# A causal attention and feed-forward layer on eight cores: projections split in two pieces, their copies moved to VectorE, and a 64-channel state update

## The chip, the cores and the metric

The kernel runs on 8 cores of one Trainium2 chip, all with the same program. Core 4b + r computes the 512 tokens of block r of sequence b (two sequences of 2048 tokens) and reads all tokens ahead of them; cores with an early block get zeros in front, so that every core does the same work on four blocks. Nothing is exchanged between cores. The metric is device microseconds of the slowest core.

## The reference, cut to what matters

```python
x = x + layernorm(attn(layernorm(x)));  x = x + layernorm(ffn(layernorm(x)))
# attn, 16 heads of 16 channels, v = x
q, k = split(x @ W_attn)
y  = softmax(causal(q k^T / 4)) @ v
e  = v[1:] - y[:-1]                               # next token's value minus y
qa = -leaky_relu(-q[1:] / 4, 0.02);  ka = sigmoid(0.02 * (x[:-1] @ W_k2) / 4)
y2 = tril(qa ka^T) @ e                             # a linear recurrence, no softmax
out = (y + y2) @ W_proj
# ffn: (silu(x wg^T) * (x wu^T)) wd^T, hidden 768
```

## The kernel before, in words

**Two rows of work.** The softmax part runs as 156 units. The queries are cut in five stretches (`STRETCH`, L71): three blocks of 512 tokens and the fourth block, the core's own, in two halves of 256. Each stretch has four groups of four heads; group q is stretch q // 4, heads q % 4, and its units u go over the chunks of 128 keys (two chunks in a unit in the last two stretches): 4, 8 and 12 units a group in blocks 0, 1 and 2, then 7 and 8. Units are numbered through (`FIRST`). The stretches begin at units 0, 16, 48, 96 and 124.

**A unit.** TensorE writes scores of two heads at a time into one half of `s_ps` (`scores`, L963), ScalarE takes their exponential into `probs` (`exp`, L549, two instructions a unit), VectorE caps the tiles on the diagonal (`mask`, L753, only the last four units of a group, or all in block 0), and TensorE multiplies with the values two units later (`values`, L976, with `LAG` = 2). A unit's tensor order is: scores of half 0, values of the unit two back, scores of half 1, then steps.

**Steps.** Everything else is a step, placed after a unit by the table in `schedule()` (L95). All engines walk this one table in its order, each doing its own part of a step. Steps of block n, by letter: L is the layernorm of 512 tokens in three parts; X transposes it, two halves; S is one of four projections (s = 0, 2 give k and s = 1, 3 give q, 128 channels each), whose result is cut in an fp16 high and low part and stored for the stacks; F is the projection with `w_k2`, two halves, whose exponential becomes `ka_exp`; R inverts 128 tokens of it; B bounds the scores from the largest parts and writes a flag, on which TensorE and VectorE branch where a block begins. For a group q: T transposes the sums and VectorE divides; G (blocks 0 to 2) or M (own block) adds ka^T e to `state`; A and Y give the local part of the recurrence. K and V do for ka and qa what S does for k and q. P, E, N, U, D, Z are the output projection, layernorms and the feed-forward part, U m being one of six pieces of the hidden layer.

**Banks.** The steps' results go into two banks of `aux` in turn (`bank_of`, `use_of`, L151): a step waits until the bank's step before it has been read. L, R, V, E and Z need none (`BANKLESS`, L145).

**Who does what, before.** After a unit's two exponentials, ScalarE does that unit's steps (`steps`, L564): it copies X (L573), writes the high part of S, K and V (L580, L585), takes the exponential of F (L593), casts N (L597) and takes that of U (L605). VectorE (`split`, L647) then writes the low part (L663), for the queries of the own block also `leak` and `qa_t` (L658, L660), and the largest (`largest`, L645); after S 3 it does `products` (L670). In a unit VectorE does the steps first and the mask behind them (L953 to L956); at u = 2 it copies the sums of the group before (`o_evac`, L746), on which T waits. TensorE's matmuls are L1044 (S), L1052 (F), L1071 (G and M: 128 channels of ka as weights, of which the 64 of the group's heads are used).

## Time and profile before

| what | value |
|---|---|
| three runs | 434.52, 431.58, 430.72 us; median 431.58 |
| the profiled execution | 435.24 us, its slowest core's span 433.3 us |
| spans of the cores | 425.0 to 433.3 us; the slowest is core 4, six others lie at 427.4 to 429.1 |
| mean granted TensorE clock | 0.968 on core 4, 0.977 to 0.988 on the others |
| busy share of core 4's span | TensorE 89%, VectorE 52%, ScalarE 70%, GpSimd 14% |

All rows below are of core 4 in the profiled execution. Its own time is 1.9 us above the span. Times in rows are microseconds from the span's start; the duration of a run of matmuls ends with a modelled drain, so the work in a row is read from the start of one run to the start of the next.

### The profile page before, as it was taken

To read this page: it belongs to the slowest core of one execution; us is meant where nothing else is said; L and a number is where in the kernel's file an instruction comes from. 1 tells how busy PE (TensorE), PEld (TensorE's weight loads), DVE (VectorE), ACT (ScalarE), POOL (GpSimd) and SP (SyncE) were. 2 spreads that over 40 slices of the span, in tenths; PEclk is the share of its full clock that TensorE was granted. 3 is DMA by queue.
4 is the path that set the end of the run, shared out by engine and by line. 5 is a ranking of instruction groups with operands and counts; after the bars stand their busy time and mean duration, and the time that the engine had idled before them with its cause. 6 is when DMAs were issued, how large, how long until landed. Compare 5 with 4: busy or idle time off the path is not lost.

```text
span 433.3 us, 8980 instructions; the slowest of 8 cores (425.0 to 433.3 us)
## 1 busy us (share of the span) xinstructions
PE 386.0 (89%) x3490; PEld 168.7 (39%) x3490; DVE 226.3 (52%) x597; ACT 303.5 (70%) x372; POOL 60.8 (14%) x74
## 2 busy tenths in 40 slices
PE   7777999798989989899998989999999997997982
PEld 2333344222325323233332234554455543545452
DVE  3566376586562496443554223323326687754645
ACT  1136467769776898778989899889886895492041
POOL 6004022220102031000410011010000012100010
PEclk9788899989999999999999999999999998999998
DMA  6678324302180002303303262420100000000000
GB/s 152 112 223 205 113 68 130 88 2 73 44 226 14 13 26 75 104 7 85 86 2 110 80 154 74 129 45 6 40 8 2 8 2 8 2 26 2 0 2 28
DMA packets 35557, 27.85 MB, mean 64 GB/s; under 512 B 10913, under 2 KB 34722, under 8 KB 35490
## 3 DMA queue, kind: packets, MB, share of 16 engines
q1 hardware_dynamic: 35506, 27.19, 23.3%
q8 instruction: 30, 0.49, 0.5%
q14 instruction: 21, 0.17, 0.2%
HBM read 16.69 MB, written 10.49 MB: 63 GB/s over the span
## 4 chain that ended last, share of the span: by engine, by line
PE 65%; ACT 12%; DVE 12%; issue 9%; DMA 2%; DVEq 0%; ACTq 0%; SPq 0%
PE o_ps L989 22%; PE s_ps L972 14%; ACT probs L555 9%; PE aux_ps L1044 8%; PE aux_ps L1052 4%; PE aux_ps L1071 4%; PE s_ps L1184 2%; PE aux_ps L1062 2%; DMA x_block<-in_x 2%; PE aux_ps L1117 2%; PE aux_ps L1126 1%; DVE e_padded L868 1%; PE aux_ps L1094 1%; DVE probs L760 1%; PE aux_ps L1099 1%
## 5 line engine op out<-in xcount | busy, mean ns | idle before, releaser
L555 ACT ACTIVATE probs<-s_ps 128x1024 f32<-128x1024 f32 (+3 forms) x312 | 272.3, 929 | 45.1 <-PE s_ps L972 43.1
L989 PE MATMUL o_ps<-probs,v_and_one 128*32 128x256 f32 (+3 forms) x1728 | 152.0, 449 | 4.0 <-DVE probs L760 2.6
L972 PE MATMUL s_ps<-q_stack,k_stack 52*128 52x256 f16 (+3 forms) x864 | 112.2, 308 | 13.6 <-ACT probs L555 12.4
L972 PEld LDWEIGHTS s_ps<-q_stack,k_stack 52*128 52x128 f16 x864 | 33.1, 93 | 137.6 <-ACT probs L555 96.8
L760 DVE TENSOR_TENSOR probs<-probs,causal 128x256 f32<-128x256 f32 x128 | 54.5, 462 | 24.9 <-ACT probs L555 24.4
L989 PEld LDWEIGHTS o_ps<-probs,v_and_one 128*32 128x32 f32 x1728 | 41.1, 109 | 46.8 <-issue 32.3
L502 POOL TENSOR_TENSOR e_padded<-v_next,y_padded 128x256 f32<-128x256 f32 (+1 forms) x20 | 12.9, 643 | 197.8 <-DVE y_padded L775 181.9
L1044 PE MATMUL aux_ps<-xn_t,w_all 128*128 128x512 f32 x64 | 36.3, 699 | 0.5 <-ACT xn_t L573 0.5
L580 ACT ACTIVATE parts_sb<-aux_ps,part_scale 128x512 f16<-128x512 f32 x16 | 11.0, 688 | 21.2 <-PE aux_ps L1044 21.2
L663 DVE SCALAR_TENSOR_TENSOR parts_sb<-aux_ps,part_scale,parts_sb 128x512 f16<-128x512 f32 x16 | 12.0, 750 | 26.4 <-ACT parts_sb L580 26.2
L905 DVE RECIPROCAL ka_exp<-ka_exp 128x256 f32<-128x256 f32 x12 | 20.3, 1725 | 4.5 <-issue 4.5
L493 POOL TENSOR_SCALAR ka_tokens<-ka_exp,valid 128x256 f32<-128x256 f32 x16 | 14.9, 934 | 49.2 <-DVE ka_exp L905 29.9
L751 DVE COPY o_t<-o_ps 128x512 f32<-128x512 f32 (+1 forms) x20 | 11.6, 578 | 15.3 <-PE o_ps L989 11.3
L1071 PE MATMUL aux_ps<-e_padded,ka_tokens 128*128 128x64 f32 x128 | 18.4, 282 | 0.0
L1044 PEld LDWEIGHTS aux_ps<-xn_t,w_all 128*128 128x128 f32 x64 | 12.4, 214 | 14.1 <-issue 12.5
L1071 PEld LDWEIGHTS aux_ps<-e_padded,ka_tokens 128*128 128x128 f32 x128 | 15.9, 191 | 3.6 <-issue 3.2
L1052 PE MATMUL aux_ps<-w_all,xn_t 128*128 128x256 f32 x64 | 17.2, 418 | 0.0
L918 DVE SCALAR_TENSOR_TENSOR local_products<-aux_ps,qa_unscale,before 128x512 f32<-128x512 f32 x16 | 12.0, 748 | 9.9 <-PE aux_ps L1085 9.6
L481 POOL TENSOR_SCALAR ka_exp<-ka_exp 128x512 f32<-128x512 f32 x6 | 9.2, 1534 | 53.4 <-ACT ka_exp L593 53.4
L1062 PE MATMUL aux_ps<-ident_f,o_t 128*128 128x128 f32 x64 | 11.2, 287 | 5.4 <-DVE o_t L751 5.4
L597 ACT CAST x1n_t_hi<-aux_ps 128x512 f16<-128x512 f32 x2 | 1.2, 582 | 20.7 <-PE aux_ps L1109 20.7
L767 DVE TENSOR_SCALAR inv_sum<-aux_ps 128x16 f32<-128x16 f32 (+1 forms) x20 | 3.4, 168 | 20.7 <-PE aux_ps L1062 20.5
(130 smaller groups left out, 335.2 us busy)
## 6 DMA issues: line engine op xcount, KB each, us to landing
parts_dram<-parts_sb SPq DMA_DIRECT2D x20, 256.0 KB, 2.2
k_stack<-parts_dram SPq DMA_DIRECT2D x16, 192.0 KB, 3.5
q_stack<-parts_dram SPq DMA_DIRECT2D x16, 192.0 KB, 3.7
parts_dram<-parts_sb SPq DMA_DIRECT2D x20, 128.0 KB, 1.9
x_block<-in_x SPq DMA_DIRECT2D x4, 512.0 KB, 7.2
xn_dram<-xn_block SPq DMA_DIRECT2D x4, 512.0 KB, 5.0
v_next<-xn_dram SPq DMA_DIRECT2D x12, 128.0 KB, 2.7
ka_stack<-parts_dram SPq DMA_DIRECT2D x4, 192.0 KB, 3.6
```

Of the source, the lines that this page charges most:

```text
L493: nc.gpsimd.tensor_scalar(kan[:, n % 2, i], kex[:, i], valid[:, tile:tile + 1], None, ALU.mult).then_inc(kan_ready, 1)
L502: nc.gpsimd.tensor_tensor(e[:, 0:k, :, 0:D], vnext[:, q % 2, 0:k].rearrange("p i (j d) -> p i j d", d=D), y[:, 0:k, :, 0:D], ALU.subtract) ...
L555: nc.scalar.activation(pr[:, unit % PRING, half, :, t0:t1], s_ps[:, 2 * half:2 * half + 2, t0:t1], ACT.Exp, scale=exp_scale).then_inc(prob ...
L663: last = nc.vector.scalar_tensor_tensor(hi_lo[:, s, 1], src, scale, hi_lo[:, s, 0], ALU.mult, ALU.subtract).then_inc(lo_ready, 1)
L760: nc.vector.tensor_tensor(tile, tile, causal[:].unsqueeze(1).to_broadcast([P, 2, P]), ALU.min).then_inc(masked, 1)
L905: nc.vector.reciprocal(kex[:, i], kex[:, i]).then_inc(inverse_ready, 1)
L972: last = nc.tensor.matmul(s_ps[:, 2 * half + odd, at + t0:at + LEN[q]], ks[of, pair, chunk * P:(chunk + 1) * P], qs[of, pair, OFF[q] + t0: ...
L989: last = nc.tensor.matmul(o_ps[PAD * j:PAD * (j + 1), q % 2, t0:LEN[q]], va[:, chunk, v0:v0 + PAD], pr[:, unit % PRING, j // 2, j % 2, at ...
L1044: last = nc.tensor.matmul(bank, w[:, k, c0:c0 + P], xt[:, k], start=(k == 0), stop=(k == KT - 1))
L1052: last = nc.tensor.matmul(bank[:, i * C:(i + 1) * C], xt[:, k, tok], w[:, k, 0:C], start=(k == 0), stop=(k == KT - 1))
L1062: last = nc.tensor.transpose(bank[:, i * P:(i + 1) * P], ot[:, i * P:(i + 1) * P], idf[:])
L1071: last = nc.tensor.matmul(bank[:, r * CG:(r + 1) * CG], kan[:, n % 2, c0 + c, m * P:(m + 1) * P], e[:, c, :, 0:D], start=(c == 0), stop=(c ...
```

## The change

- The table: S and F of blocks 1 to 3 get two entries each, a small letter (s, f) for the first piece and the capital for the second. For S the pieces are the two halves of the contraction (k = 0 and k = 1, accumulated in one bank); for F they are the two tiles of 128 tokens. The pieces stand in two units, away from those with T and G. F of block 1 moves from units 6 and 8 (groups 1 and 2) to the first units of group 4; R, L, X, B move with them.
- VectorE copies X and writes the high part of S for blocks 1 to 3, and of K; GpSimd writes the high part of V.
- ScalarE does what is left of its steps (F, N, U and block 0's) half a unit later: behind the first exponential of the next unit.
- G and M use only the 64 channels of the group's heads as weights, written to their 64 partitions of the bank with a tile position; `state` is cleared once and updated in 64 partitions.

```diff
@@ schedule() @@
-    add(q, [(u, "R", (1, u)) for u in range(TPB)])
+    add(q, [(0, "f", (1, 0)), (1, "F", (1, 0)), (2, "f", (1, 1)), (4, "F", (1, 1))] + [(4 + i, "R", (1, i)) for i in range(TPB)])
...
-    add(q + 1, [(0, "S", (3, 0)), (1, "S", (3, 1)), (4, "S", (3, 2)), (5, "S", (3, 3))])
+    add(q + 1, [(0, "X", (3, 1)), (1, "s", (3, 0)), (2, "S", (3, 0)), (4, "s", (3, 1)), (5, "S", (3, 1)), (7, "s", (3, 2)), (8, "S", (3, 2)), (9, "s", (3, 3)), (10, "S", (3, 3))])
...
-BANKLESS = ("L", "R", "V", "E", "Z")
+BANKLESS = ("L", "R", "V", "E", "Z", "s", "f")
@@ ScalarE, exp() @@
                         nc.scalar.activation(pr[:, unit % PRING, half, :, t0:t1], s_ps[:, 2 * half:2 * half + 2, t0:t1], ACT.Exp, scale=exp_scale).then_inc(probs_ready, 1)
+                        if half == 0 and unit:
+                            steps(unit - 1)
@@ ScalarE, steps() @@
                         if name == "X":
                             n, k = args
+                            if n:
+                                continue
...
-                        elif name in ("S", "K"):
...
+                        elif name == "S":
+
+                            n, s = args
+                            if n:
+                                continue
...
-                        elif name == "V":
-                            m, = args
-                            act.wait_ge(qa_ready, m + 1)
-                            act.wait_ge(stored[2 * m + Q], 2 * 16 * NQ)
-                            nc.scalar.activation(hi_lo[:, 2 * m + Q, 0], qat[:, m], ACT.Copy, scale=scale_of(Q)).then_inc(hi_ready, 1)
@@ GpSimd @@
+                def high_of_qa(m):
+
+                    pool.wait_ge(lo_ready, 4 * NQ + 2 * m + 1)
+                    pool.wait_ge(qa_ready, m + 1)
+                    pool.wait_ge(stored[2 * m + Q], 2 * 16 * NQ)
+                    nc.gpsimd.tensor_scalar(hi_lo[:, 2 * m + Q, 0], qat[:, m], scale_of(Q), None, ALU.mult).then_inc(hi_ready, 1)
@@ VectorE, split() @@
-                    dve.wait_ge(hi_ready, i + 1)
+                    scale = KA_UNIT if name == "K" else scale_of(s % 2)
+                    if n and name != "V":
+                        dve.wait_ge(stored[s], 2 * 16 * n)
+                        nc.vector.tensor_scalar(hi_lo[:, s, 0], src, scale, None, ALU.mult).then_inc(hi_ready, 1)
                     if n == OWN and s % 2 == Q:
...
+                    dve.wait_ge(hi_ready, i + 1)
@@ VectorE, added() and, alike, chunk_states() @@
-                        nc.vector.tensor_tensor(run[:, g], run[:, g], bank[:, 0:CG], ALU.add).then_inc(done, 1)
+                        nc.vector.tensor_tensor(run[half_of(q), g], run[half_of(q), g], bank[half_of(q), 0:CG], ALU.add).then_inc(done, 1)
@@ VectorE, step() @@
+                    elif name == "X" and args[0]:
+                        bank, done, use = taken(name, *args)
+                        nc.vector.tensor_copy(xt[:, args[1]], bank).then_inc(done, 1)
@@ TensorE @@
+                def projection(bank, n, s, ks):
...
+                        last = nc.tensor.matmul(bank, w[:, k, c0:c0 + P], xt[:, k], start=(k == 0), stop=(k == KT - 1), skip_group_check=True)
...
+                def tokens(bank, n, c, tiles):
...
+                    if name == "s":
+                        projection(bank, *args, [0])
+                        return
+                    if name == "f":
+                        tokens(bank, *args, [0])
+                        return
...
-                                last = nc.tensor.matmul(bank[:, r * CG:(r + 1) * CG], kan[:, n % 2, c0 + c, m * P:(m + 1) * P], e[:, c, :, 0:D],
-                                                        start=(c == 0), stop=(c == chunks - 1))
+                                last = nc.tensor.matmul(bank[half_of(q), r * CG:(r + 1) * CG], kan[:, n % 2, c0 + c, q % NG * CG:(q % NG + 1) * CG], e[:, c, :, 0:D],
+                                                        start=(c == 0), stop=(c == chunks - 1), tile_position=(0, q % 2 * CG), skip_group_check=True)
```

VectorE in the second half of group 9 and at the start of group 10, before. In the names, `parts_sb` is the high or low part, `peak` the largest, `probs<-probs,causal` a mask (two to a unit).

```order
L658 TENSOR_SCALAR q_leak<-aux_ps 128x512
L660 SCALAR_TENSOR_TENSOR qa_t<-aux_ps,q_leak 128x512
L663 SCALAR_TENSOR_TENSOR parts_sb<-aux_ps,part_scale,parts_sb 128x512
L645 TENSOR_REDUCE peak<-parts_sb 128x1
L674 TENSOR_TENSOR peak_so_far<-peak_so_far,peak 128x4
L679 TENSOR_TENSOR peak_prod<-peak_so_far 128x2
L783 TENSOR_TENSOR state<-state,aux_ps 128x64
L760 TENSOR_TENSOR probs<-probs,causal 128x2x128 x8
L751 COPY o_t<-o_ps 128x512
```

The same place now:

```order
L779 TENSOR_TENSOR probs<-probs,causal 128x2x128 x4
L675 TENSOR_SCALAR parts_sb<-aux_ps,part_scale 128x512
L677 TENSOR_SCALAR q_leak<-aux_ps 128x512
L679 SCALAR_TENSOR_TENSOR qa_t<-aux_ps,q_leak 128x512
L682 SCALAR_TENSOR_TENSOR parts_sb<-aux_ps,part_scale,parts_sb 128x512
L661 TENSOR_REDUCE peak<-parts_sb 128x1
L693 TENSOR_TENSOR peak_so_far<-peak_so_far,peak 128x4
L698 TENSOR_TENSOR peak_prod<-peak_so_far 128x2
L779 TENSOR_TENSOR probs<-probs,causal 128x2x128 x4
L770 COPY o_t<-o_ps 128x512
```

The last projection of the own block, with one more instruction, has moved from ahead of all four units with masks to between the masks of the second and the third of them.

VectorE at the start of block 1 (group 4), before and then now; `ka_exp<-ka_exp` is R, `o_t` is what T3 waits for:

```order
L905 RECIPROCAL ka_exp<-ka_exp 128x256 x2
L781 COPY state<-aux_ps 128x64
L751 COPY o_t<-o_ps 128x512
L905 RECIPROCAL ka_exp<-ka_exp 128x256 x2
L767 TENSOR_SCALAR inv_sum<-aux_ps 128x16
```

```order
L800 COPY state<-aux_ps 64x64
L770 COPY o_t<-o_ps 128x512
L786 TENSOR_SCALAR inv_sum<-aux_ps 128x16
L788 RECIPROCAL inv_sum<-inv_sum 128x16
L794 TENSOR_TENSOR y_padded<-aux_ps,inv_sum 128x16x16
L928 RECIPROCAL ka_exp<-ka_exp 128x256
L779 TENSOR_TENSOR probs<-probs,causal 128x2x128 x2
L928 RECIPROCAL ka_exp<-ka_exp 128x256
```

R has moved from ahead of the copy that T3 waits for to the four units with masks, one ahead of each pair of masks.

ScalarE around the cast N and the first pieces U of the hidden layer, before and then now:

```order
L555 ACTIVATE probs<-s_ps 128x1024 x88
L597 CAST x1n_t_hi<-aux_ps 128x512
L555 ACTIVATE probs<-s_ps 128x1024 x2
L605 ACTIVATE y_padded<-aux_ps 128x256
L555 ACTIVATE probs<-s_ps 128x1024 x2
```

```order
L572 ACTIVATE probs<-s_ps 128x1024 x89
L613 CAST x1n_t_hi<-aux_ps 128x512
L572 ACTIVATE probs<-s_ps 128x1024 x2
L621 ACTIVATE y_padded<-aux_ps 128x256
L572 ACTIVATE probs<-s_ps 128x1024 x2
```

Each step of ScalarE stands one exponential later (88 became 89), and the next ones keep their distance.

## Rows read from the trace of the kernel before

**Rows 1.** Busy time by stage (blocks 0, 1, 2, own halves); columns as named.
```profile
core 4: us, PE busy (x) PEld busy (x) DVE busy (x) ACT busy (x) POOL busy (x), PEclk, DMA share, GB/s
37.70:77.10 39.40, 37.11 (x246) 15.34 (x246) 22.98 (x55) 25.60 (x41) 6.92 (x7) 0.91 0.42 118
77.10:150.10 73.00, 66.53 (x490) 24.10 (x489) 40.80 (x97) 56.02 (x72) 11.71 (x12) 0.98 0.24 66
150.10:249.20 99.10, 92.07 (x680) 29.66 (x678) 50.25 (x105) 88.31 (x109) 14.30 (x15) 1.00 0.22 64
249.20:309.70 60.50, 57.46 (x809) 28.49 (x810) 18.53 (x54) 53.70 (x57) 6.39 (x7) 1.00 0.27 73
309.70:394.20 84.50, 79.29 (x1016) 41.28 (x1008) 51.20 (x140) 64.91 (x72) 8.30 (x16) 0.98 0.05 12
```

**Rows 2.** Who waited for whom: total us, times, longest; TensorE for exponentials.
```profile
PE s_ps L972 <- ACT probs L555: 12.4, 35, 1.0
```

**Rows 3.** Groups by shape: busy us, mean ns | idle before, releaser; full exponentials.
```profile
L555 ACT ACTIVATE probs<-s_ps 128x1024 f32<-128x1024 f32 x240 | 232.6, 1027 | 31.8 <-PE s_ps L972 30.5
```

**Rows 4.** Timeline of TensorE in a unit with a projection: start, us, what.
```profile
117.57 1.06 PE L989 MATMUL o_ps<-probs,v_and_one 128*32 128x512 f32 x8
118.57 0.39 PE L972 MATMUL s_ps<-q_stack,k_stack 52*128 52x512 f16 x2
118.89 1.98 PE L1044 MATMUL aux_ps<-xn_t,w_all 128*128 128x512 f32 x4
...
120.80 0.39 PE L972 MATMUL s_ps<-q_stack,k_stack 52*128 52x512 f16 x2
```

**Rows 5.** Timeline, the state update (G8) and, below, the 32-column matmuls of Y13.
```profile
192.06 0.97 PEld L1071 LDWEIGHTS aux_ps<-e_padded,ka_tokens 128*128 128x128 f32 x8 [0.23 <-issue]
193.09 0.10 PEld L972 LDWEIGHTS s_ps<-q_stack,k_stack 52*128 52x128 f16 x2
...
291.01 0.65 PE L1099 MATMUL aux_ps<-local_products,e_padded 128*32 128x128 f32 x16
```

**Rows 6.** Timeline at the start of block 1: R on VectorE, T3 on TensorE.
```profile
82.76 3.37 DVE L905 RECIPROCAL ka_exp<-ka_exp 128x256 f32<-128x256 f32 x2 [3.73 <-issue]
86.94 0.63 PE L1062 MATMUL aux_ps<-ident_f,o_t 128*128 128x128 f32 x4 [2.81 <-DVE o_t L751]
```

**Rows 7.** Busy time in the stretch behind that wait, columns as in rows 1.
```profile
88.00:91.70 3.70, 3.70 (x20) 0.33 (x12) 3.63 (x7) 2.68 (x3) 2.46 (x3) 0.54 0.00 0
```

**Rows 8.** Timeline of VectorE behind S(1,2) in block 0.
```profile
54.32 0.75 DVE L663 SCALAR_TENSOR_TENSOR parts_sb<-aux_ps,part_scale,parts_sb 128x512 f16<-128x512 f32 x1 [0.87 <-ACT parts_sb L580]
55.21 0.69 DVE L645 TENSOR_REDUCE peak<-parts_sb 128x1 f32<-128x512 f16 x1
55.82 0.75 DVE L760 TENSOR_TENSOR probs<-probs,causal 128x256 f32<-128x256 f32 x2
```

**Rows 9.** Timeline of VectorE behind a query projection of the own block, S(3,1).
```profile
179.10 0.69 DVE L658 TENSOR_SCALAR q_leak<-aux_ps 128x512 f32<-128x512 f32 x1 [1.32 <-ACT parts_sb L580]
179.83 0.69 DVE L660 SCALAR_TENSOR_TENSOR qa_t<-aux_ps,q_leak 128x512 f32<-128x512 f32 x1
180.44 0.74 DVE L663 SCALAR_TENSOR_TENSOR parts_sb<-aux_ps,part_scale,parts_sb 128x512 f16<-128x512 f32 x1
181.32 0.69 DVE L645 TENSOR_REDUCE peak<-parts_sb 128x1 f32<-128x512 f16 x1
```

**Rows 10.** Timeline of VectorE: first and last instructions of a layernorm (L, block 2).
```profile
96.48 1.40 DVE L175 BATCH_NORM_STATS2 st<-x_block 128x6 f32<-128x256 f32 x4
...
101.21 1.38 DVE L637 TENSOR_SCALAR xn_block<-x_block,mv 128x256 f32<-128x256 f32 x4
```

**Rows 11.** Timeline of U 3, from TensorE to ScalarE, VectorE and U 4.
```profile
360.24 0.28 PE L1117 MATMUL aux_ps<-x1n_t_hi,w_gate_sb 128*128 128x256 f16 x1 [0.76 <-DVE w_int L872]
361.32 0.39 ACT L605 ACTIVATE e_padded<-aux_ps 128x256 f32<-128x256 f32 x1 [0.77 <-PE aux_ps L1117]
361.81 0.29 DVE L866 TENSOR_SCALAR e_padded<-e_padded 128x256 f32<-128x256 f32 x1 [0.75 <-ACT e_padded L605]
...
364.87 0.40 PE L1117 MATMUL aux_ps<-x1n_t_hi,w_gate_sb 128*128 128x256 f16 x1 [1.57 <-DVE w_int L872]
```

More of the change, by code:

```diff
@@ L539, in _ @@
                             valid_features(*args)
+                        elif name == "V":
+                            high_of_qa(*args)
                         elif name == "T":
@@ L616, in _ @@
                         exp(q, u)
-                        steps(FIRST[q] + u)
+                steps(ALL - 1)
                 steps(ALL)
@@ L794, in chunk_states @@
                     nc.vector.tensor_tensor(gm[:, 0, :, 0:D], heads(run[:, g]), mine, ALU.mult).then_inc(gm_chain, 1)
-                    last = nc.vector.tensor_tensor(gm[:, 1, :, 0:D], heads(bank[:, 0:CG]), heads(run[:, g]), ALU.add).then_inc(gm_sums, 1)
+                    of = half_of(q)
+                    nc.vector.tensor_tensor(gm[of, 1, :, 0:D], heads(bank[of, 0:CG]), heads(run[of, g]), ALU.add).then_inc(gm_sums, 1)
                     dve.wait_ge(gm_sums, i + 1)
                     if q < GROUPS - NG:
-                        nc.vector.tensor_tensor(run[:, g], run[:, g], bank[:, CG:2 * CG], ALU.add).then_inc(done, 1)
+                        nc.vector.tensor_tensor(run[of, g], run[of, g], bank[of, CG:2 * CG], ALU.add).then_inc(done, 1)
                     else:
@@ L1035, in step @@
                     elif name == "S":
[L1036 to L1052 removed]
+                        last = projection(bank, *args, range(KT) if args[0] == 0 else [1])
+                    elif name == "F":
+                        last = tokens(bank, *args, range(2) if args[0] == 0 else [1])
                     elif name == "B":
```

72 lines of the change are left out of this document (35 added, 37 removed).

## The prediction

> **What bounds the kernel now.** I read the spans of the cores first, then the busy time by stage [rows 1], the waits [rows 2], and last the timeline where TensorE stands still. By stage, TensorE is idle 2.3, 6.5, 7.0, 3.0 and 5.2 us, 24.0 of 356.5 us: a stage's length less its PE column. The reader is to see that TensorE's queue sets the time nearly everywhere. A full unit costs it 0.32 for scores, 1.00 for values and 0.32 for scores again, 1.64 us, and a projection 1.91 more, from start to start [rows 4]. ScalarE's 240 full exponentials are busy 232.6 us [rows 3], 1.94 for the two of a unit; so in a unit without a step ScalarE is the slower by up to 0.3, and in a unit with one TensorE is. ScalarE is idle 28 of 172 us in blocks 1 and 2 [rows 1] and waits mostly for scores [rows 3]. A change in this kernel therefore gains by TensorE's work or by TensorE's idle time, and a faster ScalarE gains almost nothing by itself.
>
> **Part by part.** Splitting S and F leaves TensorE's work the same: 1.91 us become two pieces of 0.95. Moving F of block 1 takes 3.8 us from block 0 and adds them to block 1. Neither is a gain where TensorE is the bound.
>
> *State update.* G is eight passes in 1.03 us, 0.129 each (192.06 to 193.09), with 128 columns of weights and only 64 moving; Y's passes with 32 columns of weights take 0.65 / 16 = 0.04 [rows 5]. G and M are 64 matmuls of two passes, 128 passes. The price of 64 columns is not in the trace. Bounds: no gain, or 128 x (0.129 - 0.04) = 11.4 us. A straight line between the two rows gives 0.07; but Y's sixteen passes go round four tiles and G's all go to one, so I stay nearer to the row of G and take 0.082: **-6.0**. The Trainium skill (TensorE: Matmul & The Clock Gate, LDWEIGHTS) says that a weight load takes its number of columns over 1.2, in ns: an estimate of 107 ns before and 53 after, which would make this term -6.9. The same page (Part 3, The mechanism) speaks against it: loads overlap running matmuls only where the row group differs, and here all passes share one; by that each pass would be load plus stream, an estimate of 107 ns, and the term -2.8. The trace's 0.129 us a pass lies between.
>
> *The wait at T3.* VectorE reaches block 1 after 3.73 us at the branch, then does two R ahead of the copy that T3 needs; TensorE stands 2.81 us [rows 6], and right behind it the granted clock in 88.0 to 91.7 is 0.54 [rows 7], the 1.2 GHz level for 3.4 us, which costs 1.7 us of work at 2.4 GHz. Now the copy is first after the branch and T3 comes later, behind two pieces of F. Both go: **-4.5**. If the clock falls anyhow it is -2.8.
>
> *Small idle.* Of the 15.8 us in the first three stages, 2.8 is T3's; 12.4 in the whole span is scores waiting for exponentials, in 35 places of at most 1.0 [rows 2]. Pieces now stand in units that ScalarE bounded (groups 4, 8 and the end of 9), and ScalarE's copies of X, K and V no longer stand ahead of exponentials. I count just under half of the other 13 us as filled: **-6.3** (ends -2 and -10).
>
> *VectorE ahead of the masks.* This is the cost. VectorE does a unit's steps and then its mask, and TensorE's values two units later wait for the mask. Behind S, VectorE now does high part 0.73 (as the like L658 to L660), low part 0.89, largest 0.61, two masks 0.75 [rows 8, 9]: about 3.1 us with the signal. Before, TensorE had another whole projection of 1.91 between S and the values that need the mask; now it has a piece of 0.95 or none. So where S stands in one of the units with masks:
> - block 0, four times: TensorE gets there 2.4 to 3.0 us after S, waits 0.6 to 0.9; the last S has `products` and B one unit behind, which waits 0.9 and then 0.5. Sum 3.7, less 0.6 because the half-clock stretch there slows TensorE too: 3.1.
> - S(2,2) and S(3,2): 0.9 and 0.4.
> - S(3,3) at unit 10 of group 9: 0.73 + 0.73 + 0.61 + 0.88 + 0.61 [rows 9] + 0.4 for `products` + masks 0.75 + 0.1 = 4.8 us, and TensorE needs the mask after 1.1 + 0.3 = 1.4: a wait of **3.4**. Before, this S stood at unit 5, without masks.
> - R one by one ahead of masks: an R and a mask pair are 1.68 + 0.75 = 2.4 us [rows 6, 8] against units of 2.6, 2.1, 1.4 and 1.1 in TensorE's queue. In group 4 VectorE ends the last mask 10.9 us after unit 4 begins and TensorE wants the last mask after 8.9; most of that lies beside the three layernorm units that ScalarE bounds, leaving 1.1. In group 10, 1.5.
> - L of block 3 at units 8 to 10 of group 8: 4.1 us for its first two parts (4.7 from start to start, less 0.6 for a copy of `o_t` between) and 1.4 for the third [rows 10], with 2.2 of masks between. X3 must wait for the last: 2.3 in sum.
> - f(2,1) and f(3,1) go to the bank of the first half, which ScalarE now reads half a unit later: 0.4 each, 0.8.
>
> Sum **+13.5** (ends +5, if upstream waits shade one another, and +18).
>
> *ScalarE's steps half a unit later.* For the pieces U this is on the path: U 3 starts on TensorE at 360.24, ScalarE takes it at 361.32, VectorE at 361.81, and U 4 waits on TensorE until VectorE is done, 364.87 [rows 11]. Now an exponential comes in between, which itself waits for scores issued behind U: 0.32 + 0.1 + 0.9 = 1.3 us. U 3, 4 and 5 are such a closed loop (4.0), the first U pays once (1.3, partly in VectorE's slack of 0.4), and the cast N delays U 0 by 1.0. Sum 6 with little slack; I take **+5.5** (ends +1, if the first units' idle time takes it in, and +8, if all six pay).
>
> *The clock.* A wait of 2.8 us was followed by the low level. The new one of 3.4 is as long. One more fall is 1.7; I put half of it in: **+0.9**. V on GpSimd is hidden: its next step there is two units off.
>
> **Sum.** -6.0 - 4.5 - 6.3 + 13.5 + 5.5 + 0.9 = +3.1 us. The profiled execution goes from 435.2 to 438.3; it stood 3.7 above the median of the runs, so the median goes from 431.6 to **434.7**, 0.7% slower, which I call no change: about 1% is what a measurement can tell.
>
> **Rivals.**
> *The masks are in time (faster).* VectorE is busy about half the time in blocks 1 and 2, and my walk counts its delays one after another. If the lateness falls beside units that ScalarE bounds, as most of group 4's does, a third of it is left: 4.5 in place of 13.5, and no fall of the clock. For it: in block 2 VectorE is busy 50 of 99 us [rows 1]. Against it: S(3,3) is arithmetic on rows and alone 3.4. -6.0 - 4.5 - 6.3 + 4.5 + 5.5 = -6.8: 424.8.
> *The low clock follows each long wait (slower).* Places: group 4, the turn from group 9 to 10, and the loop of U, where by the walk above TensorE idles some 8 of 22 us. For it: rows 7 after rows 6. Against it: the last stage, which holds the loop, was at 0.98 before [rows 1] in spite of 5 us idle. Three falls instead of a half, 4.2, with the U price at 8: +9.8, so 441. It decides against the forecast once two falls come on the slowest core.
> *The update does not get cheaper (the change does not do what it says).* All passes of G load the same tile in turn; if the pitch stays at 0.129 [rows 5], the -6.0 is gone: +9.1, 440.7. The page's rule on overlap above points this way.
>
> **How the numbers follow.** Forecast 0.45, faster rival 0.19, clock rival 0.21, update rival 0.15. The two slower ones give 0.36. The range for 8 in 10 reaches down past the 1% bound into the faster case, 427.0, and up to the slower two, 440.5; it leaves out the far end of each. Faster by over 1% is below 427.3, slower above 435.9: 0.19, 0.45 and 0.36.
>
> **What would show it.** In the changed profile: the state update's eight passes in 0.65 us instead of 1.03; no wait of T3 on `o_t`; a wait of TensorE's values on VectorE's mask of 3 to 4 us at the start of group 10, and shorter ones in block 0; ScalarE's U step 1.3 us later behind U and VectorE idle that much more ahead of it; the stages of rows 1 at about 37, 70, 103, 59 and 90 us. I am wrong if the waits on masks sum to under 5 us, or if the last stage does not grow by over 3.

## The result and the profile after

The changed kernel takes 445.85 us in the median of four runs (444.22 to 449.05), the kernel before 431.34 (430.72 to 434.52) beside it: a ratio of 1.0335, 95% interval 1.0266 to 1.0404. It is slower, by more than any case of the prediction gave, and outside its range.

The busy time by stage of the slowest core, the stages cut as in [rows 1]:

```profile
core 6: us, PE busy (x) PEld busy (x) DVE busy (x) ACT busy (x) POOL busy (x), PEclk, DMA share, GB/s
32.80:71.90 39.10, 33.64 (x234) 11.79 (x230) 27.32 (x64) 21.60 (x32) 3.22 (x4) 0.91 0.51 140
71.90:142.30 70.40, 66.00 (x490) 21.49 (x490) 42.67 (x103) 53.52 (x66) 11.98 (x12) 0.98 0.26 69
142.30:253.70 111.40, 100.89 (x696) 31.68 (x694) 54.25 (x113) 85.42 (x101) 21.66 (x19) 0.94 0.20 57
253.70:313.80 60.10, 56.08 (x807) 27.07 (x808) 18.65 (x54) 53.44 (x57) 6.39 (x7) 1.00 0.29 74
313.80:403.40 89.60, 78.96 (x1017) 40.38 (x1008) 51.38 (x140) 64.44 (x72) 8.30 (x16) 0.98 0.05 11
```

Forecast were 37, 70, 103, 59 and 90. Four of the five stages are within 2.1 us of it. Block 2 is 8.4 too long, and its row tells two things: TensorE is idle 10.5 us there where it was idle 7.0, and it is busy 8.8 us longer, though only some 3 us of work (3.8 of F and about 1 for pieces, less 1.7 for the cheaper update) were moved in or added. The rest of the longer busy time goes with the PEclk column, 0.94 for 1.00. In the last stage TensorE's idle time went from 5.2 to 10.6 us.

The waits of TensorE on the same core (us in total, times, longest):

```profile
PE o_ps L1012 <- DVE probs L779: 15.5, 16, 3.5
PE s_ps L995 <- ACT probs L572: 6.0, 20, 0.5
PE aux_ps L1151 <- DVE w_int L892: 4.9, 4, 2.9
```

and two of the same rows of the kernel before, core 4:

```profile
PE o_ps L989 <- DVE probs L760: 2.6, 3, 1.3
PE aux_ps L1117 <- DVE w_int L872: 2.3, 2, 1.6
```

The waits on masks were 2.6 us in all in the kernel before and are 15.5. The waits for exponentials fell from 12.4 [rows 2] to 6.0. The waits of the pieces U (`w_int`) were 2.3 and are 4.9.

The longest new wait, at the turn from group 9 to 10, on TensorE's timeline (start, us, what, idle before):

```profile
200.06 0.45 PE L995 MATMUL s_ps<-q_stack,k_stack 52*128 52x128 f16 x4
203.99 1.08 PE L1012 MATMUL o_ps<-probs,v_and_one 128*32 128x256 f32 x8 [3.49 <-DVE probs L779]
205.01 0.61 PE L995 MATMUL s_ps<-q_stack,k_stack 52*128 52x512 f16 x2
205.54 2.07 PE L1062 MATMUL aux_ps<-w_all,xn_t 128*128 128x256 f32 x4
```

and what VectorE did meanwhile:

```profile
199.22 0.75 DVE L675 TENSOR_SCALAR parts_sb<-aux_ps,part_scale 128x512 f16<-128x512 f32 x1 [1.85 <-PE aux_ps L1053]
199.88 0.68 DVE L677 TENSOR_SCALAR q_leak<-aux_ps 128x512 f32<-128x512 f32 x1
200.60 0.69 DVE L679 SCALAR_TENSOR_TENSOR qa_t<-aux_ps,q_leak 128x512 f32<-128x512 f32 x1
201.21 0.74 DVE L682 SCALAR_TENSOR_TENSOR parts_sb<-aux_ps,part_scale,parts_sb 128x512 f16<-128x512 f32 x1
202.09 0.69 DVE L661 TENSOR_REDUCE peak<-parts_sb 128x1 f32<-128x512 f16 x1
...
203.09 1.42 DVE L779 TENSOR_TENSOR probs<-probs,causal 128x256 f32<-128x256 f32 x4
```

This is the S(3,3) of the prediction, step for step. What follows it is not. The four matmuls of a piece of F take 2.07 us behind it instead of about 1.06, and the stretches around the wait read:

```profile
199.20:202.20 3.00, 1.30 (x14) 0.28 (x13) 2.80 (x5) 1.68 (x3) 0.00 (x0) 1.00 0.22 49
202.20:209.00 6.80, 5.01 (x26) 1.92 (x26) 2.44 (x8) 1.83 (x2) 0.00 (x0) 0.51 0.84 229
```

The clock is granted in full up to 202.2, while TensorE stands, and at 0.51, the 1.2 GHz level, for 6.8 us from there. A stretch of that kind stands at this place on all eight cores, and another at 165 to 169 us on seven, at the turn from group 8 to 9. The kernel before has none in block 2 on any core. In stretches that begin between 28 and 415 us a core spent 10.7 us at the half clock in the kernel before, mean of eight, and 19.6 in the changed one.

The state update is as cheap as forecast, 187.55 to 188.16, 0.61 us where it was 1.03 [rows 5]:

```profile
187.55 0.68 PE L1105 MATMUL aux_ps<-e_padded,ka_tokens 128*64 128x64 f32 x8
188.16 0.39 PE L995 MATMUL s_ps<-q_stack,k_stack 52*128 52x512 f16 x2
```

And a piece of a projection costs more than half of it, 177.23 to 178.29, 1.06 us, where a whole one takes 1.91 [rows 4]:

```profile
177.23 1.13 PE L1053 MATMUL aux_ps<-xn_t,w_all 128*128 128x512 f32 x2
178.29 0.39 PE L995 MATMUL s_ps<-q_stack,k_stack 52*128 52x512 f16 x2
```

### The profile page after: what moved, and what is told of

It reads as the page before. It is cut to its first block, busy times and chain, and to the rows that moved or that the text cites. A ratio compares the mean times of both kernels' runs of the same rounds, so it can differ in the third digit from the quotient of the medians.

```text
span 443.1 us, 8986 instructions; the slowest of 8 cores (438.1 to 443.1 us)
## 1 busy us (share of the span) xinstructions
PE 384.8 (87%) x3490; PEld 159.9 (36%) x3490; DVE 236.1 (53%) x617; ACT 293.5 (66%) x350; POOL 65.5 (15%) x77
## 4 chain that ended last, share of the span: by engine, by line
PE 58%; DVE 19%; issue 9%; ACT 7%; DMA 5%; POOL 1%; SPq 0%; DVEq 0%; ACTq 0%; POOLq 0%
PE o_ps L1012 20%; PE s_ps L995 14%; PE aux_ps L1053 6%; ACT probs L572 5%; DVE probs L779 3%; DVE ka_exp L928 3%; DMA w_all<-in_w_k 3%; PE aux_ps L1062 3%; PE s_ps L1218 2%; PE aux_ps L1096 2%; PE aux_ps L1105 2%; PE aux_ps L1151 2%; DVE parts_sb L682 1%; PE aux_ps L1160 1%; DMA q_stack<-parts_dram 1%
## 5 line engine op out<-in xcount | busy, mean ns | idle before, releaser
L572 ACT ACTIVATE probs<-s_ps 128x1024 f32<-128x1024 f32 (+3 forms) x312 | 274.3, 927 | 92.6 <-PE s_ps L995 90.2
L1012 PE MATMUL o_ps<-probs,v_and_one 128*32 128x256 f32 (+3 forms) x1728 | 154.2, 455 | 15.8 <-DVE probs L779 15.5
L995 PE MATMUL s_ps<-q_stack,k_stack 52*128 52x256 f16 (+3 forms) x864 | 115.5, 313 | 9.1 <-ACT probs L572 6.0
L779 DVE TENSOR_TENSOR probs<-probs,causal 128x256 f32<-128x256 f32 x128 | 49.8, 433 | 9.8 <-ACT probs L572 9.4
L1053 PE MATMUL aux_ps<-xn_t,w_all 128*128 128x512 f32 x64 | 35.0, 642 | 0.0
L675 DVE TENSOR_SCALAR parts_sb<-aux_ps,part_scale 128x512 f16<-128x512 f32 x12 | 9.0, 751 | 28.8 <-PE aux_ps L1053 28.8
L498 POOL TENSOR_SCALAR ka_tokens<-ka_exp,valid 128x256 f32<-128x256 f32 x16 | 16.2, 1018 | 23.2 <-ACT ka_exp L609 14.6
L1062 PEld LDWEIGHTS aux_ps<-w_all,xn_t 128*128 128x128 f32 x64 | 11.6, 197 | 5.1 <-issue 2.4
L1053 PEld LDWEIGHTS aux_ps<-xn_t,w_all 128*128 128x128 f32 x64 | 10.1, 192 | 7.9 <-issue 5.5
L1151 PE MATMUL aux_ps<-x1n_t_hi,w_gate_sb 128*128 128x256 f16 x24 | 6.0, 276 | 7.9 <-DVE w_int L892 4.9
```

The source lines that it names most:

```text
L498: nc.gpsimd.tensor_scalar(kan[:, n % 2, i], kex[:, i], valid[:, tile:tile + 1], None, ALU.mult).then_inc(kan_ready, 1)
L572: nc.scalar.activation(pr[:, unit % PRING, half, :, t0:t1], s_ps[:, 2 * half:2 * half + 2, t0:t1], ACT.Exp, scale=exp_scale).then_inc(prob ...
L779: nc.vector.tensor_tensor(tile, tile, causal[:].unsqueeze(1).to_broadcast([P, 2, P]), ALU.min).then_inc(masked, 1)
L995: last = nc.tensor.matmul(s_ps[:, 2 * half + odd, at + t0:at + LEN[q]], ks[of, pair, chunk * P:(chunk + 1) * P], qs[of, pair, OFF[q] + t0: ...
L1012: last = nc.tensor.matmul(o_ps[PAD * j:PAD * (j + 1), q % 2, t0:LEN[q]], va[:, chunk, v0:v0 + PAD], pr[:, unit % PRING, j // 2, j % 2, at ...
L1053: last = nc.tensor.matmul(bank, w[:, k, c0:c0 + P], xt[:, k], start=(k == 0), stop=(k == KT - 1), skip_group_check=True)
```

## The experiments

All were compared with the kernel before on the same chip. The table has the median time, the ratio to the kernel before with its 95% interval, and the five stages of rows 1. A stage here is the median over the eight cores, from the first exponential of its first unit to that of the next stage, so these are a little other than the rows of one core. F of a block moves 3.8 us from one stage to the next where the order of the changed kernel is used: F(1) out of block 0 into block 1, F(2) out of block 1 into block 2.

| kernel | us | ratio (interval) | block 0 | block 1 | block 2 | own 1 | own 2 |
|---|---|---|---|---|---|---|---|
| before | 431.3 | 1 | 39.4 | 73.4 | 99.1 | 60.5 | 83.2 |
| changed | 445.9 | 1.034 (1.027 to 1.040) | 38.0 | 70.3 | 109.9 | 59.1 | 89.1 |
| e1_masks_first | 443.3 | 1.026 (1.020 to 1.032) | 34.5 | 71.0 | 111.3 | 59.1 | 89.4 |
| e2_scalar_old | 434.4 | 1.006 (1.004 to 1.009) | 38.0 | 70.2 | 106.5 | 59.1 | 82.9 |
| e3_whole | 450.0 | 1.043 (1.038 to 1.049) | 43.4 | 70.4 | 111.1 | 59.1 | 90.2 |
| e4_state_only | 427.2 | 0.986 (0.981 to 0.992) | 37.8 | 71.8 | 97.4 | 59.1 | 84.2 |
| e5_half_later_only | 447.7 | 1.036 (1.027 to 1.044) | 40.3 | 77.2 | 99.6 | 60.5 | 89.4 |
| e6_scalar_copies | 438.6 | 1.014 (1.007 to 1.022) | 38.7 | 70.4 | 109.2 | 59.1 | 84.1 |
| e7_state_masks | 426.2 | 0.987 (0.981 to 0.993) | 36.8 | 71.7 | 97.4 | 59.1 | 84.9 |
| e9_delay | 439.4 | 1.015 (1.009 to 1.022) | 38.8 | 73.6 | 106.1 | 60.5 | 83.2 |
| e10_delay_short | 434.0 | 1.000 (0.997 to 1.004) | 38.0 | 73.2 | 100.1 | 60.5 | 83.6 |
| e11_vector_copies | 423.2 | 0.976 (0.971 to 0.982) | 36.3 | 71.8 | 95.7 | 59.1 | 83.7 |
| e12_mixed | 425.6 | 0.980 (0.974 to 0.986) | 34.5 | 76.6 | 95.7 | 59.1 | 83.7 |
| e13_norm_later | 429.0 | 0.994 (0.991 to 0.996) | 34.5 | 80.2 | 95.7 | 59.1 | 83.7 |

The kernel before had medians of 431.3 to 433.6 us beside them; the highest, 433.55, belongs to e10, e11 and e12, so those are to be read by their ratio. Counts of cores whose clock fell are each from one profiled execution of a kernel.

### VectorE's masks ahead of its steps (e1_masks_first)

```diff
-                        for name, args in steps_after(FIRST[q] + u):
-                            step(name, args)
                         if PACK[q] * u >= DIAG[q]:
                             mask(q, u)
+                        for name, args in steps_after(FIRST[q] + u):
+                            step(name, args)
```

> The changed kernel, with one thing other: in a unit that has both, VectorE does the mask ahead of the unit's steps. Theory A (the loss comes from TensorE's waits for masks and from the half clock that follows the long ones in block 2): the waits of o_ps on probs (15.5 us in sum after) fall to under 5, the low-clock stretches at about 168 and 202 us go, and the time falls by 9 to 15 us against the changed kernel, to 431 to 437; the stage of block 2 falls from 111 to about 101. Rival B (the clock falls there whatever VectorE does, or the masks only hide another wait, of TensorE on the split ahead of G, Y and B): the time falls by under 5 us, to 441 or more, and low-clock stretches stay near 168 and 202.

The time fell by 2.6 us only. Block 0 gained 3.5, so that much of the mask waits there was real. The 3.5 us wait at the turn from group 9 to 10 shrank to 1.2, and the half-clock stretch at 199 to 203 us went on all eight cores; that part of theory A held. Still block 2 lost 1.4. Its waits on masks fell from 7.4 us to 2.8 (core 1), but others came up, here on that core in block 2:

```profile
PE aux_ps L1082 <- DVE xn_block L653: 3.2, 1, 3.2
...
PE o_ps L1012 <- DVE probs L779: 2.8, 3, 1.2
PE aux_ps L1111 <- POOL ka_tokens L498: 2.0, 1, 2.0
```

The layernorm of block 3, now behind the masks, is what X3 waits for, 3.2 us, and a half-clock stretch stands there (162 to 170 us) on all eight cores, as one stood by the mask's wait. Another begins at 224 to 231 us on all eight, by the 2.0 us wait for GpSimd's `ka_tokens`. Over a core the half clock comes to 23.9 us, more than the 19.6 of the changed kernel. As I read it, VectorE had more to do in those units than fits, and the order among its work only chooses who is late. By the time rival B is nearer.

### ScalarE's steps back at their place (e2_scalar_old)

```diff
                         nc.scalar.activation(pr[...], s_ps[...], ACT.Exp, scale=exp_scale).then_inc(probs_ready, 1)
-                        if half == 0 and unit:
-                            steps(unit - 1)
...
                         exp(q, u)
-                steps(ALL - 1)
+                        steps(FIRST[q] + u)
```

> The changed kernel, with ScalarE's steps back behind both exponentials of their unit. Theory (the later step lengthens the closed loop of U and nothing else): the last stage falls from 89.6 to about 84, the other stages stay within 1.5 us, in all -5 to -7 against the changed kernel, to 439 to 441. Rival (the half unit's delay pays for itself in blocks 0 to 3, since exponentials no longer stand behind F, B and N): the last stage gains the same but the others lose 2 to 4, in all -1 to -3.

It gave back 11.5 us, twice what was expected. The last stage gave 6.2, as priced. Block 2 gave 3.4, of which the prediction had 0.8, for f(2,1) and f(3,1). The matmul that waits at the end of group 8, in the changed kernel and then in this one, both on core 6:

```profile
167.02 0.85 PE L1012 MATMUL o_ps<-probs,v_and_one 128*32 128x384 f32 x8 [1.60 <-DVE probs L779]
167.80 0.23 PE L995 MATMUL s_ps<-q_stack,k_stack 52*128 52x128 f16 x2
168.32 1.08 PE L1082 MATMUL aux_ps<-ident_f,xn_block 128*128 128x128 f32 x4 [0.28 <-DVE xn_block L653]
```

```profile
163.67 0.85 PE L1010 MATMUL o_ps<-probs,v_and_one 128*32 128x384 f32 x8 [1.17 <-DVE probs L777]
164.46 0.23 PE L993 MATMUL s_ps<-q_stack,k_stack 52*128 52x128 f16 x2
164.97 0.63 PE L1080 MATMUL aux_ps<-ident_f,xn_block 128*128 128x128 f32 x4 [0.28 <-DVE xn_block L651]
```

Read the four transposes of the last line: 1.08 us at the half clock, 0.63 at the full one. Half a unit more at F, and with it at R and the masks behind R, is 0.4 us more of wait, and there the clock fell on seven cores of eight in the changed kernel and on none here. The fall at the turn from group 9 to 10 stays, on all eight cores. In sum a core is at the half clock for 10.7 us in e2, as in the kernel before, and for 19.6 in the changed kernel: all of the change's extra half clock goes with this one edit, in the last stage too, where six cores fell and two do here. The later read of F costs directly too: units 0 to 5 of group 8, where f(2,1) waits for the bank, took 14.6 us and take 14.1, and those of group 10 the same. By place, in medians of the cores: 6.2 us in the loop of U, 0.8 at the two groups with f, 2.0 in the three units at the turn from group 8 to 9, 0.5 behind the turn from group 9 to 10, and 1.8 that no core's median stage shows.

### Projections in one piece (e3_whole)

```diff
                     if name == "s":
-                        projection(bank, *args, [0])
                         return
...
-                        last = projection(bank, *args, range(KT) if args[0] == 0 else [1])
+                        last = projection(bank, *args, range(KT))
```

(and the same for the token projections)

> The changed kernel, with each projection of blocks 2 to 4 in one piece at the place of its second half. Theory C (cutting a projection in two costs about 0.1 us a piece and fills next to nothing): -1 to -4 us against the changed kernel. Rival D (pieces fill time in which TensorE would wait for exponentials, 0.3 us a unit): +2 to +6. Waits on masks should get shorter where a whole projection again lies between S and the values that need the mask, some 0.95 us each at 12 places, which adds to C.

Slower by 4.1 us in the time and by 5.4 in block 0, so rival D by its range. A piece costs its 0.1 us, but block 0 takes 43.4 us for 38.0. With nothing of the projection in the first of the two units TensorE comes to the values sooner and stands longer for the mask. The waits on masks were expected to get shorter and got longer; core 1 of e3, where the changed kernel's core 1 has 15.2:

```profile
PE o_ps L1012 <- DVE probs L779: 18.7, 15, 3.5
```

In block 0 they are 5.4 us for 3.1, with waits of 1.4, 1.5 and 2.3, and a core's half clock there is 10.6 us in the mean of eight for 3.8. The waits for exponentials, which rival D named, rose by 2.5 us in all. So the split does more good here than its 0.1 us a piece costs.

### The state update alone (e4_state_only)

```diff
-  last = nc.tensor.matmul(bank[:, r * CG:(r + 1) * CG], kan[..., m * P:(m + 1) * P], e[:, c, :, 0:D], ...)
+  last = nc.tensor.matmul(bank[half_of(q), r * CG:(r + 1) * CG], kan[..., q % NG * CG:(q % NG + 1) * CG], e[:, c, :, 0:D],
+                          ..., tile_position=(0, q % 2 * CG), skip_group_check=True)
```

(with `run` cleared at the start and VectorE's additions on 64 partitions, as in the change)

> The kernel before, with the state update of 64 channels alone. Theory (128 passes at 0.077 us in place of 0.129, all of it in TensorE's queue): -6.6 us at most against the kernel before, -4 to -7 measured (424 to 427). Rival (the updates lie beside units that ScalarE bounds, so that little of it reaches the end): -1 to -3.

4.6 us faster. The first four stages give 1.6, 1.6, 1.7 and 1.4, together 6.3, the expected price. The last gives nothing and takes 1.0: the unit with Y17 takes 6.47 us instead of 5.20, and a half-clock stretch begins at 350 to 361 us on seven cores where the kernel before has one at 360 to 365 on three. That a cheaper update leaves TensorE idle for longer there, beside ScalarE and VectorE, is my reading of it and is not shown: in other kernels with the cheaper update and ScalarE's steps at their old place seven cores (e6), five (e7), three (e11, e12), two (e2) and one (e13) have such a stretch, and in e9 and e10, whose last stage is that of the kernel before, one and two.

### ScalarE half a unit later, alone (e5_half_later_only)

The kernel before with the two edits of e2 the other way round.

> The kernel before, with ScalarE's steps half a unit later and nothing else. Undoing this part of the changed kernel gave back 11.5 us, of them 6.2 in the last stage, 3.3 in block 2, and the rest in no stage's median. Theory A (the half unit costs the loop of U its 6 us anywhere, and the other 5 only where late masks and full queues stand behind it): +6 to +8 against the kernel before, 437 to 440, with the last stage 6 longer and the other four within 1 each. Rival B (it costs its whole 11 on its own, since each projection of blocks 1 to 3, whose copies are ScalarE's in this kernel, comes half a unit later too): +10 or more, 442 or above, with blocks 0 to 3 longer by 4 or more in sum.

Rival B by the time, 16.3 us, more than the whole change loses. By place it is another thing than either: 0.9, 3.8, 0.5, 0 and 6.2 us. The 3.8 of block 1 is one event. TensorE and VectorE in group 6 of core 0:

```profile
124.77 0.28 PE L974 MATMUL s_ps<-q_stack,k_stack 52*128 52x256 f16 x2 [0.36 <-ACT probs L555]
127.34 1.93 PE L991 MATMUL o_ps<-probs,v_and_one 128*32 128x512 f32 x8 [2.29 <-DVE probs L762]
```

```profile
123.20 0.75 DVE L665 SCALAR_TENSOR_TENSOR parts_sb<-aux_ps,part_scale,parts_sb 128x512 f16<-128x512 f32 x1 [2.41 <-ACT parts_sb L582]
124.10 0.69 DVE L647 TENSOR_REDUCE peak<-parts_sb 128x1 f32<-128x512 f16 x1
...
125.92 1.95 DVE L762 TENSOR_TENSOR probs<-probs,causal 128x256 f32<-128x256 f32 x4
```

ScalarE's high part of S(2,3) is half a unit late, VectorE stands 2.41 us for it with a mask behind, and TensorE stands 2.29 for the mask. The matmuls of values behind that take 1.93 us instead of 1.06, the half clock, on seven cores of eight. In the changed kernel this S is spread out and its copy is VectorE's, so that event is not there; it has its own at other places. The rest of the 16.3, some 5 us, is in no stage's median: the slowest core of an execution adds what falls on it.

### The copies back on ScalarE (e6_scalar_copies)

Kernel e2 with the high parts and X's copies of the changed places on ScalarE, V too, as in the kernel before.

> The changed kernel with ScalarE's steps at their old place and, in addition, the copies of X, S, K and V back on ScalarE. Its neighbour, with the old place alone, takes 434.4. Theory A (a copy on VectorE stands ahead of a mask, 0.73 us each, that TensorE then waits for): the waits on masks fall from 15 us to about 10 and the time by 2 to 5, to 430 to 432. Rival B (ScalarE's copies, 14 to 16 of 0.73 and 0.88 us, stand ahead of exponentials and cost as much as they save): 433 to 436. Rival C (ScalarE was the engine short of time, as the change assumes): 437 or more.

4.2 us slower than e2: rival C. The waits on masks stayed at 14.8 us (14.5 in e2, both on core 1); the likely reason, not tested, is that VectorE waits for ScalarE's copy as long as it would copy itself. Moving them to VectorE is a gain.

### Masks first in the old order (e7_state_masks)

Kernel e4 with the edit of e1.

> The kernel before with the state update of 64 channels and, in a unit that has both, VectorE's mask ahead of the unit's steps. Its neighbour, with the update alone, takes 427.2. Theory (in the order of before, few masks are late: the long wait in groups 0 to 3 is of S(1,2) and S(1,3)): -1 to -3 against its neighbour, 424 to 426, all of it in block 0. Rival (the steps put behind the masks are late for TensorE instead, as X3's layernorm was in the changed kernel, 3.2 us): +1 to +5, 428 to 432.

1.0 us faster in the medians, 1.0 in block 0 and within 0.7 elsewhere. The ratios of the two overlap, so this edit is worth little in the old order; the size is at the theory's low end.

### One wait of VectorE's making, long and short (e9_delay, e10_delay_short)

```diff
+                        if (q, u) == (9, 10):
+                            for k in range(9):
+                                if k:
+                                    dve.wait_ge(idle_chain, k)
+                                nc.vector.memset(leak[:], 0.0).then_inc(idle_chain, 1)
                         if PACK[q] * u >= DIAG[q]:
                             mask(q, u)
```

(three instead of nine in the second)

> The kernel before, with nine writes of a spare tile (about 0.5 us each, some 5 us in all) on VectorE ahead of the last but one mask pair of group 9, so that TensorE stands about 3.5 us for it at the start of group 10, as it does in the changed kernel, where the clock fell at that place on all eight cores. Theory A (the wait brings the fall): every core shows a low-clock stretch of 3.4 to 6.8 us that begins within 4 us of the end of the wait, and block 2 grows by 5 to 7 us: 3.5 of wait and 1.7 to 3.4 of slower work. Rival B (the falls in the changed kernel come from its other, shorter waits too, and one wait alone brings none): no fall there on most cores, block 2 longer by 3 to 4.

> The kernel before, with three writes of the spare tile on VectorE ahead of the same mask pair of group 9, in place of nine. Nine made TensorE wait 4.9 us, so three leave a wait of about 1.4 to 1.7 (six steps of 0.58 less), and the price of nine was 7.0 us of stage time in block 2: 4.9 of wait and the rest slower work in 6.8 us at half clock. Theory A (any wait of that kind that is as long as the 1.6 us one in group 8 of the changed kernel, behind which six of eight cores fell, brings the fall): low-clock stretches right behind it on most cores, block 2 longer by 3.0 to 4.5 us. Rival B (short waits cost themselves alone, and the fall in group 8 had other causes, such as the thin units ahead of it): no fall on most cores, block 2 longer by 1.2 to 1.8.

The long one, on core 1, the wait and the stretch behind it:

```profile
201.17 1.08 PE L995 MATMUL o_ps<-probs,v_and_one 128*32 128x256 f32 x8 [4.91 <-DVE probs L761]
```

```profile
core 1: us, PE busy (x) PEld busy (x) DVE busy (x) ACT busy (x) POOL busy (x), PEclk, DMA share, GB/s
197.50:204.30 6.80, 3.13 (x14) 1.65 (x15) 3.50 (x9) 1.02 (x1) 0.00 (x0) 0.51 0.86 227
```

All eight cores have 6.8 us of half clock there, beginning at 197 to 203, still within the wait. The wait was 4.9 us for the 3.5 aimed at, and block 2 grew by 7.0: 4.9 of wait and 2.1 of slower work. Theory A.

The short one is a wait of 1.0 us, less than the 1.4 to 1.7 expected, and the clock behind it is whole:

```profile
core 1: us, PE busy (x) PEld busy (x) DVE busy (x) ACT busy (x) POOL busy (x), PEclk, DMA share, GB/s
196.00:200.00 4.00, 4.00 (x28) 2.02 (x26) 0.66 (x2) 3.44 (x5) 2.56 (x2) 1.00 0.65 167
200.00:205.00 5.00, 5.00 (x40) 1.31 (x38) 3.21 (x8) 4.73 (x6) 1.24 (x3) 1.00 0.00 2
```

No core fell there, block 2 grew by 1.0, the wait itself, and the time did not change measurably. Since the wait stayed below the 1.6 us that theory A speaks of, this decides nothing between A and B for a wait of that length. At this place the long wait cost 7.0 us for a length of 4.9, about one and a half times, and the short one its length.

### The copies on VectorE in the old order (e11_vector_copies)

Kernel e7 with the changed kernel's copies: X, S and K of blocks 2 to 4 on VectorE, V on GpSimd. Projections are whole and every step stands where it stood before.

> The kernel before with the state update of 64 channels, masks first, and the copies of X, S and K of blocks 2 to 4 on VectorE (V on GpSimd), projections whole and at their old places. Its neighbour without the moved copies takes 426.2. Theory A (in the old order projections stand in units without late masks, so a copy on VectorE is hidden and ScalarE's relief fills its 0.7 to 0.9 us ahead of an exponential): -1 to -4, 422 to 425. Rival B (TensorE bounds those units and its next need is VectorE's chain of high part, low part and largest, 0.73 longer by S): +1 to +4, 427 to 430. In the order of the changed kernel the copies on VectorE gained 4.2 us against ScalarE's.

Theory A. Against the kernel before the ratio is 0.976, and e7's was 0.987; block 2 gives 1.7 us more and the last stage 1.2. It is the fastest kernel of the study by its ratio, faster than the kernel before and the changed one; its interval overlaps that of e12.

### The new order for groups 0 to 4 alone (e12_mixed, e13_norm_later)

```diff
+    add(0, [(0, "X", (1, 0)), (1, "X", (1, 1))])
+    add(0, [(2 + 2 * i + k, "sS"[k], (1, i)) for i in range(4) for k in range(2)] + [(10, "B", (1,))])
+    q = NG
+    add(q, [(0, "f", (1, 0)), (1, "F", (1, 0)), (2, "f", (1, 1)), (4, "F", (1, 1))] + [(4 + i, "R", (1, i)) for i in range(TPB)])
```

and in the second also

```diff
-    add(q + 1, [(u, "L", (2, u)) for u in range(3)] + [(3 + k, "X", (2, k)) for k in range(KT)])
+    add(q + 1, [(2 + u, "L", (2, u)) for u in range(3)] + [(5 + k, "X", (2, k)) for k in range(KT)])
```

> The last kernel (64 channels, masks first, copies on VectorE, ScalarE's steps at the old place) with, in groups 0 to 4 alone, the changed kernel's order: block 2's projections (n = 1) in pieces, F and R of that block in group 4. Theory A (the new order is good where it takes T3's wait away and leaves block 0's masks in time, and bad in groups 8 and 9 alone): -2 to -4 against the last kernel, with the low-clock stretch at 77 to 83 us gone and the stages of blocks 0 and 1 at 34.5 and 74 or less. Rival B (pieces cost 0.1 us each and the units' idle time was small): 0 to +2.

> The last kernel but for block 2's layernorm (n = 2) two units later in group 5 (units 2 to 4) and its X at units 5 and 6. In the last kernel unit 3 of that group took 5.8 us where the kernel before takes 2.5, with a wait of X for the layernorm of 2.2 us and a fall of the clock behind it. Theory (that wait and its fall are all that the new order of group 4 costs): the wait goes, -3 to -5 us of stage time in block 1 (from 76.6 to 72 to 73.5), 420.5 to 422.5, faster than both kernels and than the kernel with the old order, 423.2. Rival (the copies of X at units 5 and 6 then stand ahead of masks, or S(2,0) waits for them): 424 to 427, with a new wait of o_ps on probs or of aux_ps on xn_t in groups 5 and 6.

Both expectations failed, theories and rivals. In e12 blocks 0 and 1 together take 111.1 us where e11 takes 108.1. The wait at T3 is gone. But R, which moved behind F, now stands right ahead of the layernorm: counted from the start of block 0 the layernorm ends 1 us later than in e11, in the median of the cores, while TensorE comes to X about 2 us sooner. In unit 3 of group 5 X waits for it. The two kernels in turn, the X that waits in e12 (core 1) and what waits in e13 (core 0):

```profile
93.82 1.09 PE L1079 MATMUL aux_ps<-ident_f,xn_block 128*128 128x128 f32 x4 [2.24 <-DVE xn_block L650]
```

```profile
97.13 0.63 PE L1079 MATMUL aux_ps<-ident_f,xn_block 128*128 128x128 f32 x4 [1.50 <-DVE xn_block L650]
...
103.72 1.08 PE L1102 MATMUL aux_ps<-e_padded,ka_tokens 128*64 128x64 f32 x8 [3.94 <-issue]
```

In e13 X still waits, and the state update behind it stands 3.94 us more and then runs at the half clock. The view names no releaser; what it needs is GpSimd's `e_padded`, and that needs a slice of the normalised block, which SyncE stores and reads back:

```profile
97.02 0.38 SPq L359 DMA_DIRECT2D xn_dram<-xn_block  x1
100.16 0.91 SPq L406 DMA_DIRECT2D v_next<-xn_dram  x2
```

```profile
102.89 0.72 POOL L513 TENSOR_TENSOR e_padded<-v_next,y_padded 128x256 f32<-128x256 f32 x1 [12.90 <-issue]
```

The layernorm had a second consumer, by way of the DMA queue, and moving it two units moved that one too. Neither the rival of e13 (copies ahead of masks) nor its theory saw this.

## Why the prediction was wrong

Its steps, one by one:

- **State update, -6.0.** The price was right: the eight passes take 0.61 us, 0.076 each from start to start, for a forecast of 0.082. Alone the update is 6.3 us over four stages and 4.6 in the time. The rule quoted from the Trainium skill (TensorE: Matmul & The Clock Gate, Part 3, The mechanism), that loads overlap running matmuls only where the row group differs, does not hold for these passes: they share one, and a pass takes 0.076 us where that rule gave an estimate of 0.107, and where its load alone is busy 0.133 to 0.138 us in the trace.
- **The wait at T3, -4.5.** The wait went as forecast. That its half clock went with it held only in the sense that it moved: the changed kernel has a stretch that begins at 90 to 104 us on four of its cores, and e12 has one at 88 to 97 on all eight, where X waits for the layernorm.
- **Small idle, -6.3.** As forecast by the wait that it rests on: scores wait 6.0 us for exponentials instead of 12.4.
- **VectorE ahead of the masks, +13.5.** Right in size and place: 15.5 us against 2.6 before is +12.9, and the wait in group 10 is 3.49 for a forecast of 3.4. At one place another wait came than the forecast one: at the turn from group 8 to 9, where X3 was to wait 2.3 us, it waits 0.28, and the masks ahead of it are late instead, by 1.60 and 0.32. It is there that the clock falls on seven cores.
- **ScalarE's steps half a unit later, +5.5.** The first step that failed. Its mechanism held for the last stage, 6.2 us when it was undone. But the term counted U and N alone; only 0.8 stood elsewhere in the sum, for f. Every bank that ScalarE still reads and every VectorE step behind one comes half a unit later as well, and one such delay brought a fall of the clock. Undone in the changed kernel it is worth 11.5 us, for 6.3 in the sum, and alone it costs 16.3. It is the largest single cause, and without it the change is 434.4, 0.6% above the kernel before. That this is close to the 434.7 of the forecast is chance: without these 6.3 the forecast would have been 428.4. So this step has some 5 of the 11 us that were missed. The other 6 are in e2 too, the most of it in block 2, which takes 106.5 us there for about 102.
- **The clock, +0.9.** The second step that failed. One fall at half weight was put in, after [rows 6 and 7] had shown that a wait of 2.8 us is followed by one, and 1.7 us of gain was counted for the fall at T3. The changed kernel spends 9.0 us more at half clock on a core (19.6 for 10.7), some 4.5 us of work lost at most. The two failed steps overlap: undoing ScalarE's delay takes these 9.0 us away again. What e2 keeps is the fall at the turn from group 9 to 10, 4.2 us at half clock on a core in block 2, about 2.1 of work. Experiment e9 shows by itself, on all cores, that a long wait of TensorE brings the half clock. The rival of the clock had this, at 0.21; it was the nearest of the four cases and still 5 us short, though its price for U was 8.
- **Splitting leaves TensorE's work the same.** Too low by a little, the third step that missed: 1.06 us for a piece in place of 0.955 is 0.2 a projection, over the 12 S about 2.5 us of TensorE's queue. e3 shows that splitting is still better than a whole projection at the place of the second piece.

How the 14.5 us come together: the stages of a core grew by 10.8 in the medians (366.4 less 355.6), where the forecast had 2.5 by its own five stages. The profiled executions, from which the stages are, differ by 9.6 us only (444.84 less 435.24): that of before stood 3.7 above its median, which the forecast took off, and that of after 1.0 below its own. Part of the gap is the slowest core against the median one: 4.6 us in the four runs of the changed kernel, in the median, and 2.1 to 4.0 in the sets of runs of the kernel before that stood beside the experiments. The rest I cannot place. Why the spread between executions and cores grows with the number of falls was argued, from falls that come at different lengths (3.4 or 6.8 us) on different cores, and not shown by a run of its own.

What stays open: what besides its length makes a wait bring the fall in this kernel. Of the waits shown here those of 1.0 and 1.2 us (e10, e2) came with no fall; those of 1.6 and 3.5 us in the changed kernel, 2.3 in e5 and 4.9 in e9 with one on seven or all cores. But in e5 another wait, of 2.4 us for `o_t`, in group 9, came with a fall on three cores of eight, and in e3 one of 1.6 us at 198 to 201 us, for a mask, with none. The work around them was not the same. And where the 6 us went that e2 stands above a forecast without ScalarE's delay is known only in part: the fall that stays in e2 and the dearer pieces.

## What to carry to other kernels

A step that moves a few hundred nanoseconds later on one engine has to be followed through every bank and every in-order queue behind it, to the first place without slack; pricing only the loop that is plainly closed gave half the cost here. A new wait of TensorE is not to be priced at its length alone: that of 4.9 us cost one and a half times as much, and those of 1.6 to 3.5 us came with the half clock on anything from none to all eight cores, so take the whole fall as the upper end. Test the parts of a change one at a time: two of the four here (the 64-channel update and the copies on VectorE) are a gain, one (half a unit later) by itself costs more than the whole change, and the two gains with the masks first make a kernel 2.4% faster than the one before (ratio 0.971 to 0.982).

## What the runs showed of the hardware that was not expected

A wait of 4.9 us put into a kernel that otherwise was left alone brought 6.8 us at half clock on all eight cores, and a wait of 1.0 at the same place brought none on any. A fall can begin while the wait still lasts, as at 202.2 us above. One fp32 pass (two make a matmul here) that loads 64 columns of weights and streams 64 takes 0.076 us from start to start, with 128 columns of weights 0.129. Four fp32 passes of a projection take 1.91 us in a row and 2.12 in two pieces with other matmuls between.
